# Query preparation split into four pieces inside the step pipeline, and a constant's cast moved from VectorE to ScalarE

## Chip, cores, metric

One Trainium2 chip, one core. The metric is the device time of one launch in microseconds (us), the slowest core's; with one core that is the core itself.

## What is computed

One layer of cross-attention followed by a feed-forward block, in float32. `x` is 32 batches of 56 query rows of width 128; `ctx` is 32 batches of 1500 context rows of width 128. There are 16 heads of width 8.

```python
q = layernorm(x) @ Wq + bq          # 32 x 56 x 128
k = ctx @ Wk + bk ; v = ctx @ Wv + bv   # 32 x 1500 x 128
scores = einsum('bhqd,bhkd->bhqk', q, k) / sqrt(8)
x = x + (softmax(scores) @ v merged) @ Wo + bo
x = x + relu(layernorm(x) @ W1[1] + b1[1]) @ W2[1] + b2[1]   # only expert 1 has a weight above rounding
```

## The kernel before, in words

Five instruction streams (SP for loads, POOL, PE, ACT, DVE) are written out by hand and held together by counting semaphores. The work is a software pipeline over batches. `steps` (L213) runs `step(b)` for b = -2, then `after_first`, then b = -1, 0, 1, then a hardware loop over b = 2 to 29, and b = 30 and 31. After the last step comes a tail with the feed-forward block. In step b:

- scores, exponentials and weighted sums of batch b (`score` L496, `exponent` L670, `attend` L512);
- the maxima of batch b + 1: 24 matmuls `score_max` (L476) into three PSUM banks in turn, each reduced by DVE (`reduce_max` L850); then `split_shift` (L855) and `shift_rows` (L488), which make the shift that the scores of the next step need;
- for batch b + 2: the transposes of the context, keys in a high and a low part (`project_k` L449, `store_k_hi` L693 on ACT, `store_k_lo` L872 on DVE), and 24 DMAs on SP that pack the keys by head group (L263);
- values of batch b + 1 (`project_v` L465).

Step -2 thus makes only the keys of batch 0, step -1 the first maxima and the keys of batch 1, step 0 the first scores. A step has four quarters (`SLOTS`, the last is `LAST`), each with six places `n`; the tables `MX_COUNTS`, `K_AT`, `V_AT`, `K_LO_AT` fix which product or reduction stands at which place. Each engine runs its own list strictly in that order, so an instruction that waits holds up all that is behind it on its engine.

The queries need the layer norm of x: DVE makes statistics (`row_stats` L774), ACT the root (L656), DVE the reciprocal (L785) and the normalised rows (L791, one instruction for each 128 rows, 14 in all), PE transposes them (L400), ACT stores the transposes (L664), PE projects them (L404), ACT stores the high part with the bias (L667), DVE the low part (L811). Before the change this goes in four pieces of 448 query rows. Piece 0 is made ahead of step -2. Pieces 1 to 3 are made in `rest`, the `after_first` of PE, ACT and DVE: between step -2 and step -1, together with two bias rows that are spread over the partitions (PE L412 to L415, DVE L823 and L825). PSUM has eight banks: 0 and 1 for scores, 2 to 4 for maxima (`X_BANK`), 5 for the sums, 6 and 7 (`A_BANK`, `B_BANK`) for transposes, keys and values. The pieces of `rest` use banks 1 to 3.

At the very start DVE casts the 128x128 identity to bfloat16 (`ident_bf`, L801), needed only by `shift_rows`. At the same time POOL fills `k_pack` with ones (`make_ones`, L313).

Of the kernel before, what the change touches and what calls it, by code (L numbers as in the profile page):

```python
# [19 lines left out]
F32 = mybir.dt.float32  # L20
# [22 lines left out]
def xattn_ffn_kernel(nc, x, ctx, Wk, bk, Wv, bv, Wq, bq, Wo, bo, W1, b1, W2, b2, out):  # L43
# [4 lines left out]
    KT = 12  # L48
# [17 lines left out]
    QC = 448  # L66
    NQ = TOK // QC
    TB = [(0, 4), (4, 8), (8, 12), (12, TT)]
    SCALE = float(DH) ** -0.5
    assert KT * KP == SK and KP <= 128 and TT * 128 == TOK and NQ * QC == TOK and B % 2 == 0  # L70
# [25 lines left out]
    with ExitStack() as es:  # L96
# [35 lines left out]
        c_lo = sb("c_lo", [D, SK], F32R)  # L132
        stats = sb("stats", [128, TT, 6])
# [147 lines left out]
        def _(pool):  # L281
# [103 lines left out]
            steps(pool, step, after_first=lambda: pool.wait_ge(q_lo_stored, NQ))  # L385

        @block.tensor
        def _(pe):
# [5 lines left out]
            def queries(first, last):  # L394

                for n in range(first, last):
                    lo, hi = TB[n]
                    pe.wait_ge(rows_normed, hi)
                    for t in range(lo, hi):
                        last_t = nc.tensor.transpose(ps[:, n, 128 * (t - lo):128 * (t - lo) + 128], xn[:, t], ident[:])  # L400
                    last_t.then_inc(xn_transposed, 1)
                for n in range(first, last):
                    pe.wait_ge(xnt_stored, n + 1)
                    mm(ps[:, n, 0:QC], wq_sb[:], xn_t[:, QC * n:QC * n + QC],  # L404
                       start=True, stop=True).then_inc(q_projected, 1)

            def rest():
                queries(1, NQ)
                pe.wait_ge(w_loaded, 16 * N_W)


                mm(ps[0:1, X_BANK[-1], 0:D], bv_sb[:], wo_sb[:], start=True, stop=True).then_inc(attn_row_made, 1)  # L412
                pe.wait_ge(attn_row_stored, 1)
                mm(ps[:, X_BANK[-1], 0:D], ones_row[:], attn_row[:], start=True, stop=True)
                mm(ps[:, X_BANK[-1], D:2 * D], ones_row[:], b2_row[:], start=True, stop=True).then_inc(rows_spread, 1)  # L415
                pe.wait_ge(rows_stored, 1)
                pe.wait_ge(q_lo_stored, NQ)
                pe.wait_ge(ident_cast, 1)
                pe.wait_ge(wk_split, 2)

# [9 lines left out]
            attn_flat = attn[:].rearrange("p b q -> p (b q)")  # L430

            def transpose_ctx(b, b2_, u):
                bank = T_UNIT[u]
                if u == 0:
# [108 lines left out]
            def step(b):  # L543
# [52 lines left out]
            queries(0, 1)  # L596
            pe.wait_ge(k_loaded, 32)
            steps(pe, step, after_first=rest)
# [51 lines left out]
        def _(act):  # L650
# [8 lines left out]
            def queries(first, last):  # L659
                q_flat = q_hi[:].rearrange("p b q -> p (b q)")  # L660
                for n in range(first, last):
                    lo, hi = TB[n]
                    act.wait_ge(xn_transposed, n + 1)
                    copy(xn_t[:, 128 * lo:128 * hi], ps[:, n, 0:128 * (hi - lo)]).then_inc(xnt_stored, 1)  # L664
                for n in range(first, last):
                    act.wait_ge(q_projected, n + 1)
                    nc.scalar.activation(q_flat[:, QC * n:QC * n + QC], ps[:, n, 0:QC], ACT.Identity,  # L667
                                         bias=bq_sb[:]).then_inc(q_hi_stored, 1)
# [32 lines left out]
            def step(b):  # L701
# [23 lines left out]
            nc.scalar.activation(warm[:, 0:1], eps[:], ACT.Sqrt)  # L725
            root_of_variance(0, FIRST_ROWS, FIRST_ROWS)
            act.wait_ge(q_loaded, 32)
            queries(0, 1)
# [42 lines left out]
        def _(dve):  # L771
# [16 lines left out]
            def normalise_rows(first, last):  # L788

                for t in range(first, last):  # L790
                    vec.tensor_scalar(xn[:, t], x_sb[:, t], meanvar[:, t, 0:1], rstd[:, t:t + 1],  # L791
# [9 lines left out]
            vec.tensor_copy(ident_bf[:], ident[:]).then_inc(ident_cast, 1)  # L801
# [4 lines left out]
            def queries(first, last):  # L806
                hi_flat = q_hi[:].rearrange("p b q -> p (b q)").bitcast(F32)
# [159 lines left out]
```

## Time and profile before

| | us |
|---|---|
| median of 3 runs | 848.48 (848.2 to 853.52) |
| the profiled execution | 847.98 |
| its span, first to last instruction | 845.8 |
| busy: PE / DVE / ACT / POOL | 813.7 / 680.9 / 552.5 / 430.3 |

The profiled execution took 2.2 us more than its span, for what lies around it. Busy time is an average over stages with different limits. Times in the rows are us from the start of the span; "idle before" and the arrow name what an engine waited for. A row with "xN" merges N instructions.

### The profile page before, as it was taken

What the parts mean: (1) busy time and instruction counts of PE and PEld (TensorE: products, weight loads), DVE (VectorE), ACT (ScalarE), POOL (GpSimd) and SP (SyncE); (2) the same over time, 40 slices, a digit from 0 to 9 for tenths busy, and PEclk for the clock granted to TensorE, in tenths of its full rate; (3) what the DMA queues carried; (4) which work ended last, traced back from release to release, by engine and by line L of the source; (5) the groups of instructions that cost most, each with busy time, mean ns of one, the idle gap of its engine ahead of it and who ended that gap; (6) DMA issues with size and microseconds to landing.
All of it is one profiled execution on the core that took longest, in us unless ns stands there. A gap on an engine that the chain in (4) does not pass through costs nothing.

```text
span 845.8 us, 30790 instructions
## 1 busy us (share of the span) xinstructions
PE 813.7 (96%) x10538; PEld 699.2 (83%) x10538; DVE 680.9 (81%) x1355; ACT 552.5 (65%) x1117; POOL 430.3 (51%) x688
## 2 busy tenths in 40 slices
PE   3679999999999999999999999999999999999988
PEld 2358888888888888888888888888888888888876
DVE  3787888888888888888888888888888888888855
ACT  2347676767666667666666767676667676766663
POOL 5555556654446566544465655445656544455000
PEclk9899999999999999999999999999999999999999
DMA  6655655556555655565565556655555566555101
GB/s 142 171 123 146 154 145 138 132 142 154 136 142 132 160 132 128 147 155 130 145 147 141 133 124 152 160 126 147 147 138 132 132 152 153 128 132 125 35 3 44
DMA packets 59504, 112.12 MB, mean 133 GB/s; under 512 B 20274, under 2 KB 43188, under 8 KB 59476
## 3 DMA queue, kind: packets, MB, share of 16 engines
q1 hardware_dynamic: 47188, 100.72, 48.9%
q0 software_dynamic: 12288, 11.03, 5.2%
q8 instruction: 17, 0.28, 0.1%
q14 instruction: 11, 0.09, 0.0%
HBM read 26.02 MB, written 0.92 MB: 32 GB/s over the span
## 4 chain that ended last, share of the span: by engine, by line
PE 94%; DVE 4%; ACT 1%; issue 0%; POOL 0%; POOLq 0%; ACTq 0%; DVEq 0%
PE ps L484 24%; PE ps L507 20%; PE ps L522 19%; PE ps L472 10%; PE ps L445 5%; PE ps L460 2%; PE ps L463 2%; PE ps L461 2%; PE ps L492 2%; PE ps L539 2%; DVE mx L852 2%; PE ps L531 1%; PE ps L620 1%; PE ps L628 1%; DVE ident_bf L801 1%; PE ps L404 1%
## 5 line engine op out<-in xcount | busy, mean ns | idle before, releaser
L852 DVE TENSOR_REDUCE mx<-ps 112x1 f32<-112x500 f32 x768 | 474.3, 670 | 42.4 <-PE ps L484 36.7
L675 ACT ACTIVATE probs<-ps 125x448 f32<-125x448 f32 x768 | 379.3, 552 | 194.4 <-PE ps L507 193.2
L484 PE MATMUL ps<-k_pack,q_mx 96*112 96x500 f32 x768 | 322.2, 421 | 3.3 <-DVE mx L852 2.3
L507 PEld LDWEIGHTS ps<-q_pack,k_pack 128*125 128x125 f32 x1536 | 263.3, 188 | 31.3 <-ACT probs L675 3.9
L507 PE MATMUL ps<-q_pack,k_pack 128*125 128x224 f32 x1536 | 285.7, 278 | 2.1 <-ACT probs L675 2.1
L371 POOL DMA_DIRECT2D q_mx<-q_diag x384 | 189.2, 500 | 7.5 <-issue 6.2
L522 PE MATMUL ps<-probs,v_ext 125*32 125x112 f32 (+1 forms) x6144 | 173.7, 261 | 0.0
L484 PEld LDWEIGHTS ps<-k_pack,q_mx 96*112 96x112 f32 x768 | 135.2, 176 | 37.6 <-DVE mx L852 16.7
L522 PEld LDWEIGHTS ps<-probs,v_ext 125*32 125x32 f32 (+1 forms) x6144 | 141.3, 104 | 26.3 <-issue 21.9
L347 POOL CAST q_pack<-q_mx 96x896 fp32r<-96x896 f32 x32 | 29.6, 926 | 207.1 <-PE ps L507 197.6
L335 POOL TENSOR_TENSOR c_lo<-ctx_t,c_hi 128x500 fp32r<-128x500 f32 x90 | 114.0, 1267 | 16.5 <-POOL c_hi L332 16.5
L332 POOL CAST c_hi<-ctx_t 128x500 fp32r<-128x500 f32 x90 | 54.0, 600 | 111.9 <-ACT ctx_t L690 100.5
L472 PE MATMUL ps<-wv_sb,ctx_t 128*125 128x128 f32 x768 | 103.1, 277 | 0.0
L472 PEld LDWEIGHTS ps<-wv_sb,ctx_t 128*125 128x125 f32 x768 | 91.5, 188 | 3.0
L875 DVE SCALAR_TENSOR_TENSOR k_lo<-ps,bk_sb,k_hi 128x500 fp32r<-128x500 f32 x96 | 70.6, 735 | 16.4 <-ACT k_hi L698 15.8
L698 ACT ACTIVATE k_hi<-ps,bk_sb 128x500 fp32r<-128x500 f32 x96 | 65.4, 681 | 26.6 <-PE ps L463 17.1
L684 ACT COPY v_ext<-ps 125x512 f32<-125x512 f32 x96 | 56.2, 586 | 28.0 <-PE ps L472 26.5
L690 ACT COPY ctx_t<-ps 128x500 f32<-128x500 f32 x96 | 53.2, 589 | 6.6 <-PE ps L445 3.0
L445 PE MATMUL ps<-ident,ctx_rows 125*128 125x125 f32 x384 | 52.2, 272 | 0.1
L445 PEld LDWEIGHTS ps<-ident,ctx_rows 125*128 125x128 f32 x384 | 44.4, 143 | 3.6 <-issue 0.9
L832 DVE COPY acc_sb<-ps 128x224 f32<-128x224 f32 x32 | 12.5, 391 | 41.8 <-PE ps L522 41.8
L460 PE MATMUL ps<-c_hi,wk_lo 128*128 128x500 f32 x90 | 35.4, 393 | 0.0
(91 smaller groups left out, 516.2 us busy)
## 6 DMA issues: line engine op xcount, KB each, us to landing
k_pack<-k_hi SPq DMA_DIRECT2D x256, 125.0 KB, 2.4
ctx_rows<-in_ctx_dram SPq DMA_DIRECT2D x32, 672.0 KB
k_pack<-k_lo SPq DMA_DIRECT2D x128, 125.0 KB, 2.4
k_pack<-k_hi SPq DMA_DIRECT2D x256, 62.5 KB, 2.0
q_mx<-q_diag POOLq DMA_DIRECT2D x384, 28.0 KB, 1.7
k_pack<-k_lo SPq DMA_DIRECT2D x128, 62.5 KB, 2.0
ctx_rows<-in_ctx_dram SPq DMA_DIRECT2D x32, 78.0 KB
out_dram<-probs SPq DMA_DIRECT2D x3, 256.0 KB, 2.3
```

Source lines behind the costliest of these rows:

```text
L335: nc.gpsimd.tensor_tensor(c_lo[:, cols], ctx_t[:, b2_.par, cols], c_hi[:, cols].bitcast(F32), ALU.subtract).then_inc(c_lo_made, 1)
L371: pool.dma_start(q_mx[R * term:R * term + R, b2_.par, g].bitcast(F32), q_diag[R * g:R * g + R, part].rearrange("p i q -> p (i q)").bitcast ...
L445: last = nc.tensor.transpose(ps[:, bank, KP * s:KP * s + KP], ctx_rows[:, b2_.par, UT * u + s], ident[0:KP, 0:KP])
L472: last = mm(ps[0:KP, V_UNIT[u], D * s:D * s + D], ctx_t[:, b1_.par, KP * t:KP * t + KP], wv_sb[:], start=True, stop=True)
L484: mm(ps[0:PC, X_BANK[n % len(X_BANK)], 0:UC], q_mx[:, b1_.par, p // 2, PC * (p % 2):PC * (p % 2) + PC], k_pack[0:3 * R, b1_.par, p // 2, U ...
L507: last = mm(ps[0:KP, S_BANK[half], GC * g:GC * g + GC], k_pack[:, b.par, 2 * half + g, KP * t:KP * t + KP], q_pack[:, b.par, 2 * half + g] ...
L522: last = mm(ps[R * j:R * j + hi - lo, O_BANK, PC * i:PC * i + PC], v_ext[:, b.par, t, j, lo:hi], probs[0:KP, 2 * (t % RING) + j // 2, GC * ...
L675: nc.scalar.activation(probs[0:KP, 2 * (t % RING) + half], ps[0:KP, S_BANK[half], 0:HALF], ACT.Exp, scale=SCALE).then_inc(exped, 1)
L684: copy(dst, src).then_inc(v_stored, 1)
L698: nc.scalar.activation(k_hi[:, UC * u:UC * u + UC], ps[:, K_UNIT[u], 0:UC], ACT.Identity, bias=bk_sb[:]).then_inc(k_hi_stored, 1)
L852: vec.tensor_reduce(mx[:, n % PAIRS, n // PAIRS:n // PAIRS + 1], ps[0:PC, X_BANK[n % len(X_BANK)], 0:UC], AX.X, ALU.max).then_inc(max_redu ...
L875: vec.scalar_tensor_tensor(k_lo[:, cols], ps[:, K_UNIT[u], 0:UC], bk_sb[:], k_hi[:, cols].bitcast(F32), ALU.add, ALU.subtract).then_inc(k_ ...
```

## The change

The queries are cut at 512, 512, 512 and 256 rows (the cuts `TB` of the row tiles). Piece 0 stays ahead of step -2. Piece 1 is made in step -1, pieces 2 and 3 in step 0, by calls `late_queries(b, place)` in PE, ACT and DVE. All late pieces use one PSUM bank, `B_BANK`, and rows of the `attn` buffer not yet written. The bias rows move into step -1, ahead of piece 1. The cast of the identity goes to ACT. The waits of POOL and PE for all queries move to steps 0 and 1. ACT's `late_queries` answers PE's place by place: `store_turned` (0, and 2 for piece 3) copies the transposes out of the bank, `store_q_hi` (1, and 3 for piece 3) stores the high part. `spread_rows` on PE and `store_rows` on DVE hold the bias-row instructions of the old `rest`, in `B_BANK`; `store_q_lo` is the old low-part instruction. The diff, cut to its core and ordered by engine:

```diff
--- PE
+            def turn_rows(n, bank, rows):
+                lo, hi = TB[n]
+                pe.wait_ge(rows_normed, hi)
+                for t in range(hi - lo):
+                    last = nc.tensor.transpose(ps[:, bank, 128 * t:128 * t + 128], rows[:, t], ident[:])
+                last.then_inc(xn_transposed, 1)
+            def project_q(n, bank, rows_t):
+                pe.wait_ge(xnt_stored, n + 1)
+                mm(ps[:, bank, 0:128 * (TB[n][1] - TB[n][0])], wq_sb[:], rows_t, start=True, stop=True
+                   ).then_inc(q_projected, 1)
+            def spread_rows():
...
+            def late_queries(b, place):
+                if not isinstance(b.n, int) or b.n not in (-1, 0):
+                    return
+                n = b.n + 2
+                if place == 0:
+                    pe.wait_ge(k_lo_stored, UN * (b.n + 3))
+                    if n == 1:
+                        spread_rows()
+                    turn_rows(n, B_BANK, spare_rows(n)[0])
+                elif place == 1:
+                    project_q(n, B_BANK, spare_rows(n)[1])
+                elif n == 2 and place == 2:
+                    pe.wait_ge(q_lo_stored, 3)
+                    turn_rows(3, B_BANK, spare_rows(3)[0])
+                elif n == 2:
+                    project_q(3, B_BANK, spare_rows(3)[1])
...
+                elif u == 1 and isinstance(b.n, int) and b.n in (0, 1):
+                    pe.wait_ge(q_lo_stored, (2, len(TB))[b.n])
...
                 for slot in range(SLOTS):
                     for n in range(SU):
+                        if n == 0 and slot == LAST:
+                            late_queries(b, 0)
                         if n == 2:
                             maxima(slot, "sums")
+                            if slot == LAST:
+                                late_queries(b, 1)
...
                             products(slot, EARLY)
+                            if slot == LAST:
+                                late_queries(b, 2)
...
                     products(slot, LATE)
+                    if slot == LAST:
+                        late_queries(b, 3)
...
-            steps(pe, step, after_first=rest)
+            steps(pe, step)
--- ACT
                 for slot in range(SLOTS):
                     for n in range(SU):
+                        if n == 2 and slot == LAST:
+                            late_queries(b, 0)
                         if n == 4:
+                            if slot == LAST:
+                                late_queries(b, 1)
                             stores(slot, EARLY)
...
+                    if slot == LAST:
+                        late_queries(b, 2)
...
                     stores(slot, LATE)
+                    if slot == LAST:
+                        late_queries(b, 3)
...
             nc.scalar.activation(warm[:, 0:1], eps[:], ACT.Sqrt)
+            copy(ident_bf[:], ident[:]).then_inc(ident_cast, 1)
...
                 root_of_variance(FIRST_ROWS, TT, TT)
-                queries(1, NQ)
--- DVE
-            vec.tensor_copy(ident_bf[:], ident[:]).then_inc(ident_cast, 1)
...
                 invert_std(FIRST_ROWS, TT, 2)
-                normalise_rows(FIRST_ROWS, TT)
-                queries(1, NQ)
...
+            def late_queries(b, place):
+                if not isinstance(b.n, int) or b.n not in (-1, 0):
+                    return
+                n = b.n + 2
+                if place == 0:
+                    for c in (1,) if n == 1 else (2, 3):
+                        if c == 2:
+                            dve.wait_ge(xn_transposed, 2)
+                        normalise_rows(*TB[c], spare_rows(c)[0])
+                elif place == 1 and n == 1:
+                    store_rows()
+                elif place == 2:
+                    store_q_lo(n, B_BANK)
+                elif place == 3 and n == 2:
+                    store_q_lo(3, B_BANK)
...
+                    if slot == 1:
+                        late_queries(b, 0)
+                    if slot == LAST:
+                        late_queries(b, 1)
                     for n in range(MX_FIRST[slot], MX_FIRST[slot + 1]):
...
+                        if at == (LAST, MX_COUNTS[LAST][0] + MX_COUNTS[LAST][1] + MX_COUNTS[LAST][2]):
+                            late_queries(b, 2)
                         if inside(b, 1):
                             reduce_max(b1_, n)
...
+                    if slot == LAST:
+                        late_queries(b, 3)
--- POOL
             def step(b):
                 b1_, b2_ = b.plus(1), b.plus(2)
+                if isinstance(b.n, int) and b.n == 1:
+                    pool.wait_ge(q_lo_stored, len(TB))
...
-            steps(pool, step, after_first=lambda: pool.wait_ge(q_lo_stored, NQ))
+            steps(pool, step)
```

## Rows read from the trace of the kernel before

**Rows 1.** The page's part 4: the chain that ended last, by engine.
```profile
PE 94%; DVE 4%; ACT 1%; issue 0%; POOL 0%; POOLq 0%; ACTq 0%; DVEq 0%
```
**Rows 2.** Busy time by stretch (us busy, x instructions), step 1.
```profile
79.00:103.00 24.00, 24.00 (x328) 20.96 (x326) 19.60 (x38) 16.80 (x34) 13.06 (x22) 1.00 0.61 150
```
**Rows 3.** Timeline 0 to 45: start, length, engine, line, what.
```profile
5.02 5.20 DVE L801 CAST ident_bf<-ident 128x128 bf16<-128x128 f32 x1 [5.02 <-POOL mask_parts L309]
...
5.05 5.09 POOL L313 MEMSET k_pack<- 32x6000 f32 x1
...
5.24 4.99 DVE L777 BATCH_NORM_STATS2 stats<-x_sb 128x6 f32<-128x128 f32 x4
...
11.27 1.12 DVE L791 TENSOR_SCALAR probs<-x_sb,meanvar,rstd 128x128 f32<-128x128 f32 x4
```
**Rows 4.** The chain that ended last, in order of time: start, length, what.
```profile
23.60 1.94 DVE stats L777 x10
...
26.84 1.13 DVE probs L791 x4
...
34.36 0.28 DVE attn_row L823
...
35.43 0.43 DVE rows_all L825
...
36.42 6.53 DVE mx L852 x11
...
47.12 0.85 PE ps L456 x2
...
49.45 3.52 DVE mx L852 x6
...
54.29 0.57 PE ps L492 x8
...
58.20 0.85 PE ps L445 x8
```
**Rows 5.** Groups of DVE's instructions by form: total busy us, mean ns.
```profile
L791 DVE TENSOR_SCALAR probs<-x_sb,meanvar,rstd 128x128 f32<-128x128 f32 x28 | 7.7, 342 | 0.1
...
L811 DVE SCALAR_TENSOR_TENSOR q_lo<-ps,bq_sb,q_hi 128x448 fp32r<-128x448 f32 x4 | 2.7, 684 | 7.5 <-ACT q_hi L667 7.4
...
L796 DVE TENSOR_TENSOR x_sb<-x_sb,rows_all 128x1792 f32<-128x1792 f32 x1 | 2.0, 2016 | 0.0
...
L796 DVE TENSOR_TENSOR x_sb<-x_sb,rows_all 128x256 f32<-128x256 f32 x1 | 0.4, 426 | 0.0
```
**Rows 6.** Groups of ACT's instructions by form, 0 to 36.
```profile
L698 ACT ACTIVATE k_hi<-ps,bk_sb 128x500 fp32r<-128x500 f32 x3 | 2.0, 677 | 1.8 <-PE ps L456 1.8
L664 ACT COPY probs<-ps 128x512 f32<-128x512 f32 x3 | 1.8, 585 | 5.7 <-PE ps L400 5.7
```
**Rows 7.** Timeline of SP's queue: the last DMA of key packs 1 and 2 (batch 0).
```profile
23.03 0.59 SPq L263 DMA_DIRECT2D k_pack<-k_lo  x1
...
24.93 0.59 SPq L263 DMA_DIRECT2D k_pack<-k_lo  x1
```
**Rows 8.** DMA issues between 21.7 and 25: KB each, median us from issue to landing.
```profile
k_pack<-k_lo SPq DMA_DIRECT2D x2, 125.0 KB, 3.3
```
**Rows 9.** Busy time by stretch; after POOL's count stands the granted clock.
```profile
24.00:27.00 3.00, 0.00 (x0) 0.00 (x0) 2.59 (x20) 0.30 (x1) 2.41 (x6) 0.51 0.82 241
```
**Rows 10.** Timeline of PE, last quarter of step 0.
```profile
72.03 0.46 PE L507 MATMUL ps<-q_pack,k_pack 128*125 128x224 f32 x2
...
73.69 1.36 PE L522 MATMUL ps<-probs,v_ext 125*32 125x112 f32 x48
...
77.52 0.57 PE L492 MATMUL ps<-ident_bf,shift 112*32 112x112 bf16 x8 [0.29 <-DVE shift L870]
```
**Rows 11.** Timeline of ACT, last quarter of step 0: two exponentials.
```profile
72.80 0.99 ACT L675 ACTIVATE probs<-ps 125x448 f32<-125x448 f32 x2
```
**Rows 12.** Timeline of POOL, step 0: the third of three such subtractions.
```profile
64.17 1.28 POOL L335 TENSOR_TENSOR c_lo<-ctx_t,c_hi 128x500 fp32r<-128x500 f32 x1 [0.18 <-POOL c_hi L332]
```

More of the change, by code:

```diff
@@ L65, in xattn_ffn_kernel @@
     TT = TOK // 128
-    QC = 448
-    NQ = TOK // QC
     TB = [(0, 4), (4, 8), (8, 12), (12, TT)]
     SCALE = float(DH) ** -0.5
-    assert KT * KP == SK and KP <= 128 and TT * 128 == TOK and NQ * QC == TOK and B % 2 == 0
+    assert KT * KP == SK and KP <= 128 and TT * 128 == TOK and B % 2 == 0
     ST = 3
@@ L132, in xattn_ffn_kernel, with spare_rows @@
         c_lo = sb("c_lo", [D, SK], F32R)
+        attn_flat = attn[:].rearrange("p b q -> p (b q)")
+        def spare_rows(n):
+            size = 128 * (TB[n][1] - TB[n][0])
+            at = 1024 if n == 3 else 512
+            return (attn_flat[:, at:at + size].rearrange("p (t d) -> p t d", d=D), attn_flat[:, 1280:1280 + size])
         stats = sb("stats", [128, TT, 6])
@@ L392, in _ @@
             mm(ps[:, O_BANK, 0:GC], ident[:], probs[:, 2 * RING - 1, 0:GC], start=True, stop=True).then_inc(acc_zeroed, 1)
[L394 to L405, printed above, removed]
@@ L407, in rest @@
-            def rest():
-                queries(1, NQ)
+            def turn_rows(n, bank, rows):
[8 more added lines that the diff above has]
+                   ).then_inc(q_projected, 1)
@@ L657, in root_of_variance, with store_turned, store_q_hi @@
                                      bias=eps[:]).then_inc(rows_std, 1)
[L659 to L668, printed above, removed]
+            def store_turned(n, bank, rows_t):
+                act.wait_ge(xn_transposed, n + 1)
+                copy(rows_t, ps[:, bank, 0:128 * (TB[n][1] - TB[n][0])]).then_inc(xnt_stored, 1)
+            def store_q_hi(n, bank):
+                lo, hi = (128 * t for t in TB[n])
+                act.wait_ge(q_projected, n + 1)
+                nc.scalar.activation(q_hi[:].rearrange("p b q -> p (b q)")[:, lo:hi], ps[:, bank, 0:hi - lo],
+                                     ACT.Identity, bias=bq_sb[:]).then_inc(q_hi_stored, 1)
+            def late_queries(b, place):
[3 more added lines that the diff above has]
+                if place == 0:
+                    store_turned(n, B_BANK, spare_rows(n)[1])
+                elif place == 1:
+                    store_q_hi(n, B_BANK)
+                elif n == 2 and place == 2:
+                    store_turned(3, B_BANK, spare_rows(3)[1])
+                elif n == 2:
+                    store_q_hi(3, B_BANK)
             def exponent(b, n):
@@ L786, in invert_std, with normalise_rows @@
                 dve.wait_ge(rows_rstd, n)
-            def normalise_rows(first, last):
+            def normalise_rows(first, last, rows=None):
                 for t in range(first, last):
-                    vec.tensor_scalar(xn[:, t], x_sb[:, t], meanvar[:, t, 0:1], rstd[:, t:t + 1],
+                    vec.tensor_scalar(xn[:, t] if rows is None else rows[:, t - first], x_sb[:, t], meanvar[:, t, 0:1], rstd[:, t:t + 1],
                                       ALU.subtract, ALU.mult).then_inc(rows_normed, 1)
@@ L804, in _, with store_q_lo @@
             row_stats(0, FIRST_ROWS, 0)
-            def queries(first, last):
-                hi_flat = q_hi[:].rearrange("p b q -> p (b q)").bitcast(F32)
-                lo_flat = q_lo[:].rearrange("p b q -> p (b q)")
-                for c in range(first, last):
-                    dve.wait_ge(q_hi_stored, c + 1)
-                    vec.scalar_tensor_tensor(lo_flat[:, QC * c:QC * c + QC], ps[:, c, 0:QC], bq_sb[:],
-                                             hi_flat[:, QC * c:QC * c + QC], ALU.add, ALU.subtract
-                                             ).then_inc(q_lo_stored, 1)
+            def store_q_lo(n, bank):
+                cols = slice(128 * TB[n][0], 128 * TB[n][1])
+                dve.wait_ge(q_hi_stored, n + 1)
+                vec.scalar_tensor_tensor(q_lo[:].rearrange("p b q -> p (b q)")[:, cols],
+                                         ps[:, bank, 0:128 * (TB[n][1] - TB[n][0])], bq_sb[:],
+                                         q_hi[:].rearrange("p b q -> p (b q)").bitcast(F32)[:, cols],
+                                         ALU.add, ALU.subtract).then_inc(q_lo_stored, 1)
             def rest():
@@ L818, in rest, with store_rows, late_queries @@
                 invert_std(FIRST_ROWS, TT, 2)
-                normalise_rows(FIRST_ROWS, TT)
-                queries(1, NQ)
+            def store_rows():
                 dve.wait_ge(w_loaded, 16 * N_W)
                 dve.wait_ge(attn_row_made, 1)
-                vec.tensor_tensor(attn_row[:], ps[0:1, X_BANK[-1], 0:D], bo_row[:], ALU.add).then_inc(attn_row_stored, 1)
+                vec.tensor_tensor(attn_row[:], ps[0:1, B_BANK, 0:D], bo_row[:], ALU.add).then_inc(attn_row_stored, 1)
                 dve.wait_ge(rows_spread, 1)
                 vec.tensor_copy(rows_all[:].rearrange("p r d -> p (r d)"),
-                                ps[:, X_BANK[-1], 0:2 * D]).then_inc(rows_stored, 1)
+                                ps[:, B_BANK, 0:2 * D]).then_inc(rows_stored, 1)
+            def late_queries(b, place):
+                if not isinstance(b.n, int) or b.n not in (-1, 0):
+                    return
+                n = b.n + 2
+                if place == 0:
+                    for c in (1,) if n == 1 else (2, 3):
[8 more added lines that the diff above has]
+                    store_q_lo(3, B_BANK)
             def store_acc(bm):
@@ L918, in _ @@
             dve.wait_ge(q_loaded, 32)
-            queries(0, 1)
+            store_q_lo(0, 0)
             dve.wait_ge(k_loaded, 32)
```

14 lines of the change are left out of this document (7 added, 7 removed).

## The prediction
> **What bounds the kernel now.** I read the page's chain first. PE holds 94% of it [rows 1], so over most of the span nothing is gained that does not free PE. The windows by step say the same: in step 1 PE is busy 24.00 of 24 us, DVE 19.60 [rows 2]. All later steps are built like step 1, and the change touches none of them. So the question is only when step 1 begins, and the rest follows as a shift. For that I read the chain in order of time from the start to step 0 [rows 4], then the timelines of the start [rows 3], of SP's queue [rows 7] and of the last quarter of step 0 [rows 10, 11]. Ahead of step 0 the chain is mostly DVE: the casts and statistics of the start, then the reductions.
>
> The sum goes against the profiled execution: 847.98 us, a span of 845.8 and 2.2 around it. That is 0.5 under the median of the runs shown.
>
> **1. The cast of the identity goes to ACT.** On DVE it took 5.20 us, and it ended 0.08 after POOL's fill of `k_pack`, which ran beside it from 5.05 to 10.14. The four statistics behind it start at 5.24 and all end with it, at 10.23 [rows 3]. On ACT the cast costs nothing: ACT waits for DVE's statistics there anyway, and its wait is longer than a 128-column copy (a 512-column one takes 585 ns [rows 6]). Without the cast the statistics end at about 5.24 + 4 x 0.19 = 6.0 (ten take 1.94 [rows 4]). From their end to the first normalisation there were 11.27 - 10.23 = 1.04 us, so the normalisation could start at 7.1 instead of 11.27: 4.2 us earlier. But it is also an instruction of DVE from SBUF to SBUF with one tensor as input, as the cast is, and POOL's fill still runs until 10.14. If it is held as the cast was, its four instructions end near 10.2 + 3 x 0.26 + 0.1 = 11.1 instead of 12.39, which is 1.3 earlier. Piece 0 has 512 columns instead of 448 and takes 0.2 back in PE, ACT and DVE. So the front gives 1.1 or 4.0; from 0 to 4.2 is the bound.
>
> Which one? No row shows the normalisation beside a POOL instruction, so I compare durations [rows 5]. An addition of 256 columns takes 426 ns and one of 1792 takes 2016: 1.035 ns a column and 161 fixed. L811, with one per-partition operand, takes 684 for 448 columns: 59 more than that line. The normalisation takes 342 for 128 columns with two such operands. At one column a step it would be 293 + 49 for both; at two columns a step, 227 + 115, or 57 for each, which fits the 59. So I take it to run two columns a step, as a plain cast can, and to be held: 1.1 us.
>
> The Trainium skill bears on this (SBUF — State Buffer, Who interferes with whom): copies, casts and tensor-scalar operations of VectorE between SBUF tensors can take a second port pair that they share with GpSimd, whoever starts first keeps it for the whole instruction, and reductions never take it. The cast's 5.20 us agree. By this rule the front gives 1.1, without it 4.0.
>
> **2. Step -1 starts earlier but holds more.** Times in this part are on the old clock, ahead of the shift of part 1. In `rest` ten normalisations began at 26.84, and the first reduction came at 36.42 [rows 4]. Now DVE is free for reductions at 26.84. The first maximum needs three DMAs of pack 1: issued last at 23.03, landing 3.3 later, at 26.3 [rows 7, 8]; so the first reduction starts at about 27.1. The third needs pack 2: 24.93 + 3.3 = 28.2. Then PE has eight transposes ahead of the fourth maximum and four ahead of the sixth; eight took 0.85 [rows 4], but the granted clock was 0.51 there [rows 9], the lower level (1.2 GHz), after PE had stood idle, and at that they take 1.7. So the sixth reduction ends between 31.9 and 33.2; four normalisations of piece 1 take 1.13 [rows 4], and reduction 7 starts near 33.6. Before, at 0.594 each (11 in 6.53 [rows 4]), it started at 39.98. That is 6.4 gained. From there to the end of reduction 20 both kernels have the same work.
>
> In the last quarter the old DVE needed four reductions and the split: from 50.6 (49.45 + two of the six in 3.52) to 54.29 [rows 4], 3.7. The new one counts from 0: bias rows with their two round trips to PE, 1.5 (34.36 to 35.86 [rows 4]); four transposes on PE (half of 0.85) with hand-offs, 2.0; only then the maximum queued behind them, so reductions 21 and 22 run from 2.5 to 3.7, while ACT copies the transposes out (0.59 [rows 6]) to 2.65 and PE projects (0.85 for 500 columns [rows 4], 0.87 for 512) to 3.65; the next maximum is behind that, reduction 23 ends at 4.7; ACT's high part (0.68 [rows 6]) is done at 4.4, DVE's low part (0.684 for 448 columns [rows 5], 0.75) at 5.45; the last reduction at 6.05; the split, 1.33, at 7.4. So 3.7 is given back and 6.4 - 3.7 = 2.7 is left. Bounds: 0.5 if PE stays at the lower clock throughout, 5 if the waits overlap better.
>
> What could be late next is not: SP's key packs of batch 1 hang on DVE's second low key part, which moves ahead with the reductions; POOL's packing of the queries and its second fill move ahead by its removed wait.
>
> **3. Step 0 holds more, and here PE pays.** PE's added work is six transposes and two projections: 0.43 + 0.87 + 0.21 + 0.44 = 2.0 us, none of it beside other PE work. The waits come on top, counted from 72.03 [rows 10]. Transposes to 72.5. Two scores and two maxima to 73.4. The projection waits for ACT: two exponentials of 0.49 [rows 11] come first there, then the copy, until 74.45, so PE stands 1.1 us; projection to 75.4. Two maxima, the weighted sums (about 1.3 [rows 10]), two scores and values: 78.4. The transposes of piece 3 wait for the low part of piece 2: two exponentials to 78.45, high part to 79.2, low part to 79.95, so PE stands 1.5 us. Behind that low part on DVE is the last reduction (0.6) and the split (1.33): the shift matmuls L492 come at 81.95 against 77.52 [rows 10], 4.4 later, and PE stands again. The projection of piece 3 adds 0.44 and a hand-off: step 1 begins 5.0 later. The last low part is then stored about 1 us into step 1. Two things wait for it there: POOL's copy of the packed queries, with the products of the next queries behind it, which no score needs before step 2; and PE's second block of transposes, some 3 us into the step. I cost both at nothing; had PE to wait there, the price would be the low part's delay, a us or two. Bounds: 2.0 (work alone) and 7.
>
> DVE's six normalisations (1.6 us) are placed in quarter 1. DVE's slack there takes them if nothing holds them. But POOL runs three casts and three subtractions in just that quarter (the last subtraction at 64.17, 1.28 long [rows 12]). If the normalisations are held as in part 1, one such wait is 1.28; I take 0.8 for what slack leaves, bounds 0 and 4.
>
> **Sum.** -1.1 - 2.7 + 5.0 + 0.8 = +2.0: 847.98 + 2.0 = 850.0. A change within 1% (8.5 us) is about what a measurement of this kernel cannot tell from none, so I forecast no change.
>
> **Rivals.**
> - *The normalisation is not held* (chance 0.22). The front gives 4.0, the 0.8 falls away: -4.0 - 2.7 + 5.0 = -1.7, 846.3 us. For it: at 49 ns for both operands the durations fit too. Against: 57 and 59 agree better.
> - *Step 0's normalisations take turns with POOL, and the change ends slower* (0.17). Place: quarter 1 of step 0. Price: three subtractions of 1.28 in place of 0.8, 3 us more, so +5: 853.0. It decides from the point where a normalisation waits for a POOL instruction each time instead of once; then reductions 7 on are late, and with them PE's fourth maximum of the quarter. Against: DVE's instructions come back to back and could keep their turn. No row here shows such turns. The same section of the Trainium skill says that the later of the two blocks fully until the first is done, which is what makes the price a whole subtraction.
> - *The waits of step 0 and step -1 overlap* (0.09). Step 0 costs its PE work of 2.0 and one wait of 1.1, step -1 gives 5: -1.1 - 5 + 3.1 = -3.0, or -5.9 with the front at 4.0; 843.5 between. For it: ACT is the least busy of the three. Against: every hand-off named above is behind an instruction in program order.
> - The rest, 0.04, lies outside.
>
> The forecast has 0.48, with 847.5 to 852 as its own range.
>
> **How the numbers follow.** The range runs from the overlapping case (843.5) to a little over the taking of turns (853), 854.5, and leaves out less than 2 in 10. Faster by over 1% is under 840.0: it needs the overlap, the front at 4.0 and more, 0.04. Slower by over 1% is over 857: turns and the lower clock through step -1 together, 0.05. Within 1%: 0.91.
>
> **What would show it.** Right: ACT runs the identity's cast at about 5.2; DVE's statistics end near 6; the first normalisation ends just after 10.2; the first reduction starts near 26; L492 of step -1 near 50.5 and that of step 0 near 79; step 1 and all behind it 24 us a step as before. Wrong: a normalisation that ends before 8 (first rival), normalisations of over 0.6 us in step 0 one after the other (second), PE without gaps at the projections of step 0 (third), or another length of the later steps, which none of this foresees.

## The result: slower by 0.95%, outside the range

| | before | after |
|---|---|---|
| median of 7 runs, us | 848.48 (848.2 to 853.52) | 857.33 (856.24 to 858.63) |
| the profiled execution, us | 847.98 | 856.24 |
| its span, us | 845.8 | 854.1 |

The ratio after / before is 1.0095, with a 95% interval of 1.0074 to 1.0116. The forecast was 850.0 and its range ended at 854.5. The two profiled executions differ by 8.3 us, against +2.0 predicted. Executions of one kernel differ with PE's mean granted clock: those of the kernel before, in all runs, took 848.0 to 850.0 us at 0.994 and 853.5 to 853.6 at 0.988, and the seven of the kernel after lie between 0.982 and 0.988. These are the page's busy times and its chain by engine after the change:

```profile
PE 820.4 (96%) x10538; PEld 704.3 (82%) x10538; DVE 681.5 (80%) x1354; ACT 553.3 (65%) x1118; POOL 431.5 (51%) x688
...
PE 94%; DVE 4%; ACT 1%; issue 0%; POOL 0%; SPq 0%; DMA 0%; POOLq 0%
```

They hardly differ from before [rows 1]: PE is still the bound. It is busy 6.7 us longer (813.7 before) with as many instructions as before (10538), so its added time is not added work. All of it lies ahead of step 1, where its mean granted clock is lower: 0.80 instead of 0.90 from 23 to the first score of step 0, and 0.94 instead of 1.00 from there to step 1. The steps behind the change are as long as before. From DVE's first copy of the sums (`acc_sb`, at the start of step 1) to the end of the span there are 845.8 - 80.94 = 764.9 us before and 854.1 - 89.22 = 764.9 after. So all 8.3 us arise before step 1, and a table of moments shows where. Moments of before without a row group are read from the same timeline.

| us from the span's start | before | after | moved | predicted |
|---|---|---|---|---|
| last low key part of step -2 starts | 22.86 | 22.43 | -0.4 | -1.1 |
| reduction 7 of step -1 starts | 39.98 | 33.49 | -6.5 | -7.5 |
| reduction 20 ends | 50.6 | 44.09 | -6.5 | -7.5 |
| shift matmuls of step -1 | 54.29 | 52.88 | -1.4 | -3.8 |
| first score of step 0 | 55.68 | 55.46 | -0.2 | -3.8 |
| last low key part of step 0 starts | 71.26 | 74.57 | +3.3 | -3.0 |
| shift matmuls of step 0 | 77.52 | 85.36 | +7.8 | +1.4 |
| first copy of the sums, step 1 | 80.94 | 89.22 | +8.3 | +2.0 |

The start, from the timeline of the kernel after (start, length, engine, line, what, and in brackets the wait), answers to [rows 3]:

```profile
5.06 5.09 POOL L319 MEMSET k_pack<- 32x6000 f32 x1
...
5.12 0.86 DVE L827 BATCH_NORM_STATS2 stats<-x_sb 128x6 f32<-128x128 f32 x4
5.14 0.28 ACT L775 CAST ident_bf<-ident 128x128 bf16<-128x128 f32 x1
6.84 3.96 DVE L841 TENSOR_SCALAR probs<-x_sb,meanvar,rstd 128x128 f32<-128x128 f32 x4
...
14.59 2.88 PE L465 MATMUL ps<-ident,ctx_rows 125*128 125x125 f32 x12
```

The statistics now take 0.86 us instead of 4.99, and the four normalisations take 3.96 instead of 1.12: the first of them hangs until POOL's fill ends at 10.15, as predicted. But the twelve context transposes take 2.88, where the same twelve took 2.28 before: PE came to them earlier and ran them slower.

Step -1, same view:

```profile
26.40 1.26 DVE L916 TENSOR_REDUCE mx<-ps 112x1 f32<-112x500 f32 x2
...
32.47 1.11 DVE L841 TENSOR_SCALAR attn<-x_sb,meanvar,rstd 128x128 f32<-128x128 f32 x4
33.49 3.01 DVE L916 TENSOR_REDUCE mx<-ps 112x1 f32<-112x500 f32 x5
...
44.09 0.27 DVE L871 TENSOR_TENSOR attn_row<-ps,bo_row 1x128 f32<-1x128 f32 x1
...
47.18 2.08 PE L411 MATMUL ps<-attn,wq_sb 128*128 128x512 f32 x2
...
52.88 0.93 PE L512 MATMUL ps<-ident_bf,shift 112*32 112x112 bf16 x8 [2.19 <-DVE shift L934]
53.74 2.07 PE L492 MATMUL ps<-wv_sb,ctx_t 128*125 128x128 f32 x8
```

The first reduction comes at 26.40 instead of 36.42 [rows 4], and reduction 20 ends 6.5 us earlier. From there to the shift matmuls there were 3.7 us; now there are 8.8. The projection of 512 columns takes 2.08, against 0.87 in the prediction. Busy time by stretch says why (stretch, its length, busy us and count of PE, weight loads, DVE, ACT and POOL, then the granted clock, DMA share, GB/s):

```profile
44.00:46.00 2.00, 1.07 (x7) 0.88 (x8) 0.78 (x3) 0.00 (x0) 1.35 (x3) 0.98 0.94 210
46.00:48.00 2.00, 2.00 (x6) 1.12 (x5) 1.04 (x2) 0.59 (x1) 0.00 (x0) 0.50 0.88 202
...
54.00:56.00 2.00, 2.00 (x10) 2.00 (x11) 0.10 (x1) 0.52 (x2) 0.00 (x0) 0.50 0.51 121
...
66.00:68.00 2.00, 2.00 (x10) 1.73 (x9) 2.00 (x5) 1.58 (x4) 2.00 (x5) 0.60 0.26 61
...
82.00:84.00 2.00, 0.67 (x7) 0.50 (x6) 1.31 (x2) 1.13 (x3) 0.00 (x0) 1.00 0.31 70
```

While PE waits for the bias rows (44 to 46) it is busy half of the time, and from 46 to 48 it has half the clock (1.2 GHz); the same happens behind its wait for the split, at 54. Step 0, timeline, answers to [rows 10, 12]:

```profile
61.11 3.16 DVE L841 TENSOR_SCALAR attn<-x_sb,meanvar,rstd 128x128 f32<-128x128 f32 x6
62.09 1.29 POOL L341 TENSOR_TENSOR c_lo<-ctx_t,c_hi 128x500 fp32r<-128x500 f32 x1 [0.18 <-POOL c_hi L338]
...
64.91 0.48 PE L504 MATMUL ps<-k_pack,q_mx 96*112 96x500 f32 x1 [1.62 <-DVE mx L916]
...
77.80 1.13 PE L411 MATMUL ps<-attn,wq_sb 128*128 128x512 f32 x2 [0.89 <-DVE mx L916]
...
83.50 0.44 PE L406 MATMUL ps<-ident,attn 128*128 128x128 f32 x2 [1.33 <-DVE q_lo L858]
85.36 0.57 PE L512 MATMUL ps<-ident_bf,shift 112*32 112x112 bf16 x8 [1.00 <-DVE shift L934]
...
86.84 0.60 PE L411 MATMUL ps<-attn,wq_sb 128*128 128x256 f32 x2
...
89.22 0.39 DVE L896 COPY acc_sb<-ps 128x224 f32<-128x224 f32 x1 [0.70 <-PE ps L542]
```

Two losses stand here. The six normalisations, beside POOL's casts and subtractions, take 3.16 us, PE stands 1.62 behind them, and from 66 it has a granted clock of 0.60. And in the last quarter PE waits three times for the hand-offs of pieces 2 and 3 and for the split, 0.89, 1.33 and 1.00.

### The profile page after: what moved, and what is told of

The parts are those of the page before. It is cut to its first block, busy times and chain, and to the rows that moved or that the text cites. A ratio compares the mean times of both kernels' runs of the same rounds, so it can differ in the third digit from the quotient of the medians.

```text
span 854.1 us, 30793 instructions
## 1 busy us (share of the span) xinstructions
PE 820.4 (96%) x10538; PEld 704.3 (82%) x10538; DVE 681.5 (80%) x1354; ACT 553.3 (65%) x1118; POOL 431.5 (51%) x688
## 4 chain that ended last, share of the span: by engine, by line
PE 94%; DVE 4%; ACT 1%; issue 0%; POOL 0%; SPq 0%; DMA 0%; POOLq 0%
PE ps L504 24%; PE ps L527 20%; PE ps L542 19%; PE ps L492 10%; PE ps L465 5%; PE ps L480 2%; PE ps L483 2%; PE ps L481 2%; PE ps L512 2%; PE ps L559 2%; DVE mx L916 1%; PE ps L551 1%; PE ps L649 1%; PE ps L657 1%; PE ps L411 1%; DVE probs L841 1%
## 5 line engine op out<-in xcount | busy, mean ns | idle before, releaser
L504 PE MATMUL ps<-k_pack,q_mx 96*112 96x500 f32 x768 | 325.6, 426 | 8.9 <-DMA k_pack<-k_lo 4.6
L465 PE MATMUL ps<-ident,ctx_rows 125*128 125x125 f32 x384 | 54.1, 279 | 0.0
```

The costliest lines, as they stand in the source:

```text
L465: last = nc.tensor.transpose(ps[:, bank, KP * s:KP * s + KP], ctx_rows[:, b2_.par, UT * u + s], ident[0:KP, 0:KP])
L504: mm(ps[0:PC, X_BANK[n % len(X_BANK)], 0:UC], q_mx[:, b1_.par, p // 2, PC * (p % 2):PC * (p % 2) + PC], k_pack[0:3 * R, b1_.par, p // 2, U ...
```

## Experiments

The theory after this result: step 0 pays about 5 us for the hand-offs of its last quarter and about 3.5 for normalisations that take turns with POOL; step -1 gains 6.5 and loses it again to waits, most of all for the bias rows, and to PE's lower clock behind them. Rivals: the cast, the transposes in `B_BANK` or the new waits themselves cost the time. Ratios are against runs of the kernel before on the same chip; unless said otherwise, the edit is made to the kernel after. In the moments, "shift -1" and "shift 0" are the shift matmuls of these steps: 54.29 and 77.52 before, 52.88 and 85.36 after, so 23.23 and 32.48 us apart. These moments come from one profiled execution each.

**The cast alone**, in the kernel before; `copy` stands in ACT's list:

```diff
-            vec.tensor_copy(ident_bf[:], ident[:]).then_inc(ident_cast, 1)
+            copy(ident_bf[:], ident[:]).then_inc(ident_cast, 1)
```

> The kernel before with one edit alone: ScalarE casts the identity. In the changed kernel the four normalisations of piece 0 still waited for POOL's fill (3.96 us for four), and the lower clock after the shorter wait took part of the gain back, so that the last low key part came only 0.43 us earlier there. Theory: the same here, 0.3 to 1.5 us faster than before, within 847 to 848.2. Rival (the cast's 5.2 us was worth what it took on the chain): 4 us faster, 844.

Ratio 0.9996 (0.9975 to 1.0016). The shift of step -1 comes 0.7 us earlier:

```profile
53.60 0.57 PE L492 MATMUL ps<-ident_bf,shift 112*32 112x112 bf16 x8 [1.67 <-DVE shift L870]
```

Its four normalisations take 3.97, its twelve transposes 2.87. The last low key part of step -2 comes 1.3 us earlier (21.60), not the 0.43 expected; part of that is lost in `rest`, whose projections take 3.26 instead of 2.69. So the front is worth 0.7 at the shift in the profiled execution, nothing that can be measured in the whole, and a gain of 4 us is out.

**The normalisations of pieces 2 and 3 move from step 0 to step -1**, into rows of the buffer that are still free there:

```diff
-            at = 1024 if n == 3 else 512
+            at = (0, 512, 0, 1024)[n]
...
-                if place == 0:
-                    for c in (1,) if n == 1 else (2, 3):
-                        if c == 2:
-                            dve.wait_ge(xn_transposed, 2)
+                if place == 0 and n == 1:
+                    for c in (1, 2, 3):
```

> The changed kernel with the six normalisations of step 0 moved to step -1, behind those of piece 1 (POOL issues DMAs there; piece 2 gets rows of its own). Theory (in step 0 they were held by POOL's casts and subtractions, 3.16 us for six, which cost 3.4 us of PE with the clock's fall behind it; in step -1 four took 1.11): the six take 1.6 us, step -1 ends 0.5 to 1.6 later, the last quarter of step 0 begins 3 earlier relative to step 0's start, in all 1.5 to 3 us faster than the changed kernel, near 854.5. Rival (DVE's 1.6 us of work is the cost, wherever it stands): within 0.5 us of the changed kernel.

Ratio 1.0066 (1.0041 to 1.0091), 855.19 us. The ten normalisations take 2.64 in step -1, where POOL runs no cast; the shifts come at 54.79 and 83.75, 28.96 apart, 3.5 less than after. The clock does not fall in step 0, in the stretch in which it was 0.60 after:

```profile
54.79 0.83 PE L512 MATMUL ps<-ident_bf,shift 112*32 112x112 bf16 x8 [2.19 <-DVE shift L932]
...
83.75 0.57 PE L512 MATMUL ps<-ident_bf,shift 112*32 112x112 bf16 x8 [0.99 <-DVE shift L932]
```

```profile
66.00:68.00 2.00, 2.00 (x14) 1.69 (x13) 1.69 (x4) 1.82 (x5) 2.00 (x3) 1.00 0.03 8
```

So the normalisations cost step 0 3.5 us by where they stand; moved, they cost step -1 1.9, of which 1.5 is their own time (2.64 instead of 1.11).

**No cast and no subtraction of POOL in step 0.** The keys of batch 2 are projected in float32 instead of in a high and a low part:

```diff
-                if inside(b):
+                if inside(b) and not (isinstance(b.n, int) and b.n == 0):
```

(in POOL; PE's branch and the counters behind it follow suit)

> The changed kernel with the keys of batch 2 projected in float32, as those of batches 0 and 1 are, so that POOL does no cast and no subtraction in step 0; the six normalisations stay where they are. PE does three projections at 0.85 instead of three times three at 0.23, 0.5 us more. Theory (POOL held the normalisations): the six take 1.6 instead of 3.16 us, reduction 7 comes 1.5 us earlier, PE's wait of 1.6 us ahead of the fourth maximum of the quarter and the lower clock after it go, 1.5 to 3 us faster, near 854.5. Rival (they are slow of themselves in that place): 3.16 again and 0.5 us slower.

Ratio 1.0076 (1.0051 to 1.0101), 856.3 us. This leaves the normalisations where they are and takes their neighbour away:

```profile
54.57 0.57 PE L512 MATMUL ps<-ident_bf,shift 112*32 112x112 bf16 x8 [1.79 <-DVE shift L934]
...
62.52 1.61 DVE L841 TENSOR_SCALAR attn<-x_sb,meanvar,rstd 128x128 f32<-128x128 f32 x6
...
84.13 0.57 PE L512 MATMUL ps<-ident_bf,shift 112*32 112x112 bf16 x8 [1.00 <-DVE shift L934]
```

They take 1.61 instead of 3.16, and the granted clock is 1.00 from 64 to 70. The shifts are 29.56 apart, 2.9 less than after. Up to 1.2 of that can be PE's own: its key products are 3.0 us busy instead of 4.2 in this form, where 0.5 more was expected. Only 1.2 of the 2.9 show at the second shift, since in this execution the first came 1.7 later (54.57).

**The bias rows ahead of the first maximum**, where they were before the change, with bank 0 (`rest` holds their products, and DVE's part moves along):

```diff
-            def store_rows():
...
-            steps(pe, step)
+            steps(pe, step, after_first=rest)
```

> The changed kernel with the bias rows taken out of step -1's last quarter: PE's three small matmuls and VectorE's two stores go ahead of the first maximum, between step -2 and step -1, where DVE waits for packs and for ScalarE's root (bank 0). Theory (in the last quarter they hold PE and DVE 1.5 us, and the low activity there lets the clock fall): the shift matmuls of step -1 come 1.0 to 2.5 us earlier than 52.9, the first reduction 0.3 later than 26.4; in all 1 to 3 us faster than the changed kernel, near 854.5. Rival (only moved): within 0.5 us of it.

Ratio 1.0047 (1.0033 to 1.0062), 852.94 us. The first reduction still starts at 26.48, so the rows cost nothing there, and the shift of step -1 comes 3.8 us earlier than after:

```profile
49.06 0.86 PE L515 MATMUL ps<-ident_bf,shift 112*32 112x112 bf16 x8 [2.20 <-DVE shift L933]
...
79.93 0.93 PE L515 MATMUL ps<-ident_bf,shift 112*32 112x112 bf16 x8 [1.00 <-DVE shift L933]
```

The prediction had priced them at 1.5. From 40 to 48 the granted clock is 1.00 here, and it falls only after 48, at the wait for the split (2.20).

In step 0 this kernel has the same hold as the kernel after (six normalisations in 3.15) and the same wait of PE behind it, but the granted clock stays at 1.00 from 58 to 78:

```profile
57.24 3.15 DVE L844 TENSOR_SCALAR attn<-x_sb,meanvar,rstd 128x128 f32<-128x128 f32 x6
...
61.03 0.48 PE L507 MATMUL ps<-k_pack,q_mx 96*112 96x500 f32 x1 [1.62 <-DVE mx L915]
```

```profile
62.00:64.00 2.00, 2.00 (x12) 1.69 (x11) 2.00 (x5) 1.84 (x4) 2.00 (x5) 1.00 0.22 50
```

The shifts are 30.87 apart, 1.6 less than after. So of the 3.5 that the normalisations cost step 0, about 1.6 is the lower clock behind the wait and 1.9 the hold with the wait, by these single executions.

**PE kept busy in step -1's last quarter**, by eight unused products of 256 columns where it waited: two ahead of the wait for `attn_row`, one ahead of that for `rows_all`, one ahead of `project_q(1)`, four ahead of `shift_rows`:

```diff
+            def keep_busy(k):
+                for _ in range(k):
+                    mm(ps[:, 0, 0:256], wq_sb[:], xn_t[:, 0:256], start=True, stop=True)
...
+                keep_busy(2)
...
+                keep_busy(1)
...
+                        keep_busy(1)
...
+                        keep_busy(4)
```

> The changed kernel with eight matmuls of 256 columns added on PE in its waits of step -1's last quarter (results unused, bank 0). Theory (PE fell to the lower clock there because it stood idle, and the projection, the maxima, the shift and the values at half speed cost 2.4 us): the granted clock stays 1.0 from 44 to 56, the projection takes 1.1 instead of 2.08, step 0 begins 1.5 to 2.4 us earlier, near 855. Rival (the chain of hand-offs costs it, not the clock): no gain or slower by up to 1 us, since the added matmuls stand ahead of real ones.

Ratio 1.0069 (1.0045 to 1.0093), 855.66 us. First two stretches, then PE's timeline:

```profile
44.00:46.00 2.00, 2.00 (x12) 1.26 (x11) 0.79 (x3) 0.00 (x0) 1.35 (x3) 1.00 0.95 212
46.00:48.00 2.00, 2.00 (x10) 1.23 (x9) 1.26 (x2) 0.58 (x1) 0.00 (x0) 1.00 0.87 196
...
84.00:86.00 2.00, 2.00 (x10) 1.91 (x9) 0.00 (x0) 0.52 (x2) 0.00 (x0) 0.50 0.40 98
```

```profile
47.04 1.08 PE L411 MATMUL ps<-attn,wq_sb 128*128 128x512 f32 x2
...
51.64 0.57 PE L520 MATMUL ps<-ident_bf,shift 112*32 112x112 bf16 x8 [0.46 <-DVE shift L944]
...
82.81 0.66 PE L520 MATMUL ps<-ident_bf,shift 112*32 112x112 bf16 x8 [0.99 <-DVE shift L944]
85.26 1.06 PE L411 MATMUL ps<-attn,wq_sb 128*128 128x256 f32 x2
```

The same projection takes 1.08 instead of 2.08, with nothing else changed: so the lower clock is a cost of its own. The shift of step -1 comes 1.24 earlier, that of step 0 2.55. Then the clock falls at another place, behind the waits of step 0's last quarter, and at the first copy of the sums (88.29) 0.9 of the 2.55 are left.

The intervals of three of these kernels (the normalisations moved, no casts of POOL, PE kept busy) overlap that of the kernel after, 1.0074 to 1.0116. Their gains are thus not shown by whole times, but by the traces; that of the early bias rows is shown by both.

**All late pieces in step -1**, spread over its quarters in banks 0 and 1, which no score uses yet, with the bias rows early (the same calls at other places):

```diff
+                if at == (1, 3):
+                    turn_rows(1, 0, xn[:, TB[1][0]:TB[1][1]])
+                elif at == (1, 5):
+                    project_q(1, 0, xn_t[:, 128 * TB[1][0]:128 * TB[1][1]])
+                elif at == (2, 0):
+                    turn_rows(2, 1, xn[:, TB[2][0]:TB[2][1]])
+                elif at == (2, 2):
+                    project_q(2, 1, xn_t[:, 128 * TB[2][0]:128 * TB[2][1]])
...
```

> The changed kernel's parts placed anew: pieces 1 to 3 all in step -1, spread over its quarters so that each hand-off has one or more reductions between (banks 0 and 1, rows in the probability buffer), bias rows early as in the run beside it, the cast on ScalarE; step 0 holds nothing new. Theory (the loss lies in hand-offs queued ahead of reductions in step -1's last quarter, 3.6 us, and in step 0, 8.4 us, not in making the queries late): first reduction near 26.8, shift matmuls of step -1 at 49 to 51 instead of 54.3 in the kernel before, those of step 0 23.2 after them; 3 to 5 us faster than the kernel before, 844 to 846. Rival (the first steps are bound by the work of DVE and the key packs, so nothing is to be had): within 1.5 us of the kernel before.

Ratio 0.9961 (0.9946 to 0.9976), 845.23 us: faster than the kernel before.

```profile
49.45 0.57 PE L516 MATMUL ps<-ident_bf,shift 112*32 112x112 bf16 x8 [2.08 <-DVE shift L928]
...
72.69 0.57 PE L516 MATMUL ps<-ident_bf,shift 112*32 112x112 bf16 x8 [0.29 <-DVE shift L928]
```

The shifts are 23.24 apart, as before the change. With a reduction or two between a hand-off and its use, three pieces cost step -1 less than it gained: its shift comes 4.8 earlier than before.

**Pieces 2 and 3 back in step 0's last quarter**, the rest as in the last kernel and all normalisations in step -1:

```diff
+                elif place == 0:
+                    pe.wait_ge(k_lo_stored, UN * (b.n + 3))
+                    turn_rows(n, B_BANK, spare_rows(n)[0])
+                elif place == 1:
+                    project_q(n, B_BANK, spare_rows(n)[1])
...
```

> Piece 1 made early in step -1 and the bias rows early, as in all_m1; all normalisations in step -1; pieces 2 and 3 in step 0's last quarter at the very places of the changed kernel. So it differs from all_m1 in those hand-offs alone. Theory (they cost what the prediction worked out, 5.0 us, of which 2.0 is PE's work and the rest waits for ScalarE and VectorE): shift matmuls of step -1 one to two us earlier than in all_m1 (less work there), those of step 0 27.5 to 28.5 after them instead of 23.2; 3 to 5 us slower than all_m1, 847.5 to 850. Rival (in step 0 they cost only PE's work, since the rest was POOL and the clock): 0.5 to 1.5 us slower than all_m1.

Ratio 1.0042 (1.0027 to 1.0056), 853.73 us.

```profile
52.53 0.57 PE L519 MATMUL ps<-ident_bf,shift 112*32 112x112 bf16 x8 [1.69 <-DVE shift L945]
...
73.74 1.13 PE L411 MATMUL ps<-attn,wq_sb 128*128 128x512 f32 x2 [0.89 <-DVE mx L927]
...
81.30 0.88 PE L519 MATMUL ps<-ident_bf,shift 112*32 112x112 bf16 x8 [0.99 <-DVE shift L945]
```

The shifts are 28.77 apart, 5.5 more than with all pieces in step -1, and PE's waits of 0.89 and 0.99 are those of the kernel after. A granted clock of 0.52 and 0.63 from 54 to 58 has a part in the 5.5. One expectation failed: step -1 has less to do here, yet its shift comes 3.1 later than in the last kernel, and the ratio is 0.8% above that kernel's, about 7 us, where 3 to 5 were expected. From 24 to 40 its granted clock was 0.50, against 0.79 there; why is not settled. A candidate is that its ten normalisations stand in one block (2.64 from 32.34), where the last kernel has them in three: the kernel with the normalisations moved has the same block, and also 0.50 from 36 to 40, against 1.00 after. No run tests this alone.

The other two rivals are settled in part by the trace of the kernel after. The transposes that got PE's moved waits for the queries show no wait (57.92 and 90.30). For `B_BANK` PE waits 0.22 in step -1 (43.06) and, in step 0, the 1.33 ahead of piece 3's transposes: they need the low part of piece 2 stored only because both pieces use that bank. The prediction had this wait in its sum, at 1.5; how much of the 5.0 a second bank would save, no run shows.

**The cast back on DVE**, all late pieces in step -1:

```diff
-            copy(ident_bf[:], ident[:]).then_inc(ident_cast, 1)
+            vec.tensor_copy(ident_bf[:], ident[:]).then_inc(ident_cast, 1)
```

> all_m1 with the identity's cast back on VectorE. Theory (the cast on ScalarE lets piece 0 be normalised only 1.3 us earlier, since POOL's fill holds it either way, and the half speed of PE after the shorter wait takes part back): 0.3 to 1.2 us slower than all_m1. Rival: 3 us or more slower.

Ratio 0.9963 (0.9943 to 0.9983): the cast's place makes no difference that could be measured here either. The profiled execution, 850.31, is the longest of ten (844.84 to 850.31), and it shows a second hold of a normalisation by a fill of POOL. First DVE, then POOL:

```profile
36.91 5.24 DVE L836 TENSOR_SCALAR probs<-x_sb,meanvar,rstd 128x128 f32<-128x128 f32 x2
```

```profile
36.90 5.09 POOL L319 MEMSET k_pack<- 32x6000 f32 x1
```

With the cast on ACT the same two took 0.61, at 35.09, ahead of the fill, which came at 36.20, half a us after they ended. The other nine executions took 844.84 to 850.01; whether the longer ones have this hold too is not shown, since only one was profiled.

**PE kept busy ahead of piece 0**, in the kernel with only the cast moved and in that with all late pieces in step -1: four unused products of 224 columns.

```diff
+            for _ in range(4):
+                mm(ps[:, 1, 0:GC], ident[:], probs[:, 2 * RING - 1, 0:GC], start=True, stop=True)
```

> The kernel before with the identity's cast on ScalarE and the same four added matmuls ahead of piece 0. Theory (half speed on PE took back part of what the cast gave): 1 to 2 us faster than with the cast alone, 845.5 to 847. Rival: no change against it.

> The kernel of the run beside it with four matmuls of 224 columns more on PE ahead of piece 0, where PE stands idle from 6.2 to 10.9 (results unused, bank 1). Theory (the transposes and key projections of step -2 run at half speed because PE was idle): twelve transposes take 1.3 to 1.6 instead of 2.9 us, the last low key part comes 1 to 2 us earlier, 842.5 to 845. Rival: no change, or 0.3 slower.

With the cast alone the ratio is 0.9986 (0.9977 to 0.9995). The shift of step -1 comes at 52.93, 0.7 earlier than without the products; but from 54 to 58 the granted clock is 0.56 and 0.58, where it was 1.00 without them, and the shift of step 0 comes at 77.16 against 76.82. What was won was given back. With all pieces in step -1 the ratio is 0.9952 (0.9935 to 0.9969), the lowest median of all, 844.12; the shift of step -1 comes 1.3 earlier than in the kernel without the products, but the intervals of the two overlap, so a gain by the products is not shown. The expectation for the twelve transposes, 1.3 to 1.6 us, failed: they took 2.88 as without the products. What got shorter are the transposes and the projection of piece 0 (last section), and with them the last low key part comes 1.3 earlier (20.67 against 21.95).

## Why the prediction was wrong, point by point

- **Front: -1.1 predicted, -0.4.** The reading of the normalisation was right: the durations in [rows 5] said that it could be held by POOL, and it was, until 10.15. The Trainium skill states this rule (SBUF — State Buffer, Who interferes with whom): a DVE instruction that takes the port pair shared with POOL and an instruction of POOL exclude each other for the length of a whole instruction. The trace agrees: 3.96 instead of 1.12 beside a fill, 3.16 instead of 1.61 beside casts and subtractions, 5.24 instead of 0.61 beside the second fill. What failed is the silent step behind it, that PE would do the rest at the old pace: twelve transposes took 0.6 more and four key projections 2.54 instead of 1.94. With the cast alone, where the projections took 1.97 and piece 0 is no wider, the 1.3 of the prediction were there.
- **Step -1: -2.7 predicted; with the front -3.8, measured -1.4 at the shift and -0.2 at the first score of step 0.** The 6.4 gained by the reductions came, save 0.3. The last quarter was priced from rows at the upper clock. The bound "0.5 if PE stays at the lower clock throughout" named what happened, but the value taken did not: 8.8 us instead of 7.4 from reduction 20 to the shift, and then the shift matmuls at 0.93 instead of 0.57 and values at 2.07 instead of 1.14, which put the first score 1.2 later still. With PE kept busy the 2.55 were back at the next shift. The other part of the quarter, the bias rows with two round trips, was priced at 1.5 and is worth 3.8, clock included.
- **Step 0's quarters 1 and 2: +0.8 predicted, +3.5.** This is the second rival, given 0.17, and it priced the effect at 3 more than the 0.8, so 3.8. Its mechanism was found, but that 3.8 is near 3.5 is luck: the hold itself is 1.55 (3.16 - 1.61), not three subtractions. PE waits 1.62 behind it, at the maximum that the rival names, and then has the lower clock from 66, which the rival does not name. Moving the normalisations away gave the 3.5 back, taking POOL's work away 2.9, some of it PE's shorter products; in both the clock stayed at 1.00.
- **Step 0's last quarter: +5.0 predicted, +5.0.** From the last low key part to the shift there are 10.79 us, before 6.26: 4.5 against 4.4, and 0.5 for the projection of piece 3. The waits were 0.89, 1.33 and 1.00, where 1.1, 1.5 and one for the split were named. Putting pieces 2 and 3 there again cost 5.5.
- **Costed at nothing, and rightly:** ACT's cast (0.28), POOL's and PE's moved waits for the queries, the steps behind step 0.

The sum by terms: -0.2 for front and step -1, +3.5, +5.0, together +8.3, where the prediction had -3.8, +0.8 and +5.0. So of the 6.3 us that it missed, 3.6 lie in the front and step -1 and 2.7 in the turns with POOL. Both contain PE's lower clock, and the range had room for either miss, not for both together. The prediction named the pair ("turns and the lower clock through step -1 together") as what would take the time over 857, at a chance of 0.05. Its reason for forecasting no change, that a measurement can't tell one within 1% from none, did not hold: the interval is 0.2% to either side.

What stays open is why the clock falls behind one wait and not behind another (last section). So the 3.6 of step -1 is no fixed price: another execution of the same kernel can have its falls elsewhere, as the shift at 54.57 without POOL's casts shows, in a step -1 that this edit does not touch.

## What to carry to other kernels

Work that is put into gaps of a pipeline pays for its hand-offs, not for its instructions: three engines in a row cost 5 us in one quarter of step 0. In step -1, with a reduction or two between them, the same pieces left that step 4.8 us earlier than before the change and step 0 as long as before. Price a chain that makes PE wait at both levels of its clock, with the values behind it, before choosing one. A DVE instruction like this normalisation, from SBUF to SBUF with per-partition operands, belongs in a stretch in which POOL neither fills nor casts nor subtracts; beside POOL's DMA issues ten of them took 2.64, against 2.65 in the kernel before.

## What the runs showed of the hardware

The falls of the granted clock that are named above each came behind a stretch in which PE had waited, but not each such stretch was followed by one. After 1.07 busy of 2 us it fell to 0.50 (after, 44 to 48); after 0.67 and 1.00 busy of 2 us it stayed at 1.00 (after, 82 to 88). The kernel before had the same, 0.61 busy and no fall:

```profile
52.00:54.00 2.00, 0.61 (x6) 0.41 (x4) 1.83 (x7) 0.59 (x1) 0.00 (x0) 1.00 0.96 210
54.00:56.00 2.00, 1.71 (x19) 1.62 (x20) 0.83 (x3) 0.56 (x2) 0.00 (x0) 1.00 0.73 166
```

Filling one gap can be followed by a fall at a later one: with eight products in step -1 it came at 84, where there was none after, and with four ahead of piece 0 at 54, where there was none with the cast alone.

At the start of the span the granted clock can't be taken from its column. In the kernel after it stands at 1.00 from 10 to 22, yet the twelve transposes take 2.88. Eight of the same kind take 1.87 at 27.89, where the column says 0.50, and 1.02 at 57.92, where it says 1.00. In the kernel with all pieces in step -1 and four products ahead of piece 0 they take 2.88 too, and there the column says 0.60:

```profile
14.00:17.00 3.00, 3.00 (x12) 2.14 (x11) 0.75 (x1) 2.05 (x4) 1.08 (x2) 0.60 0.41 69
```

In that kernel the four transposes ahead of them took 0.66 instead of 1.09, and the projection 1.34 instead of 2.07. So the durations, not the column, tell the level there.
